# FFN rows split into fp16 halves before the transposes instead of after them

### Which function is being tuned?

```python
h = concat([cls_tok, patches @ W_proj.T + b_proj])            # (128, 197, 192)
h = h + long_conv(layernorm(h))
n = layernorm(h)
e = argmax(n @ Wg + bg)                                       # 4 experts
h = h + gelu(n @ W1[e] + b1[e]) @ W2[e] + b2[e]               # 192 -> 768 -> 192
```

### What was edited?

Before, the normalised fp32 rows were turned by four fp32 transposes. The last 128 of 192 channels were turned in the second pair, so that channels 64 to 127 were there twice; ScalarE cast the result to fp16, and VectorE then took the low halves as two differences against PSUM. Now VectorE casts the rows to fp16 as they lie, and takes the low half of channels 128 to 191 and of channels 0 to 127 as differences in SBUF; the 384 fp16 columns per row are turned by six fp16 transposes into fp16 PSUM, and one ScalarE copy of 768 columns brings them to SBUF. The normalised rows have one buffer instead of two. Each transpose waits for the row split (`x_split`), the row split of tile i+2 stands at the end of VectorE's program for tile i, and the second-layer wait in block 4 is for ScalarE's copy. The matmuls of both layers are as before.

```diff
         xt = take([4, 2, ROW])
-        xn = take([2, 2, D])
-        xT = take([2, 2 * TS], F16)
-        xTl = take([2, TS], F16)
+        xn = take([2, D])
+        xs = take([2, 3 * P], F16)
+        xT = take([2, 3 * TS], F16)
+        ident16 = take([P], F16)
...
+        xT_ps = ps[:, 7, 0:3 * TS // 2].bitcast(F16)
...
-            def split_x(i, s):
-                dve.wait_ge(xT_high, i + 1)
-                dve.tensor_tensor(xTl[:, s, :], ps[:, 7, 0:TS], xT[:, s, 0:TS], ALU.subtract).then_inc(xT_low, 1)
-
-                dve.tensor_tensor(xT[0:LOW, s, TS:2 * TS], ps[LOW:P, 7, TS:2 * TS], xT[LOW:P, s, TS:2 * TS],
-                                  ALU.subtract).then_inc(xT_low, 1)
+            def split_rows(i):
+
+                dve.wait_ge(xn_ready, i + 1)
+                wait(dve, xT_turned, i)
+                dve.tensor_copy(xs[:, :, 0:D], xn[:, :, :]).then_inc(x_cast, 1)
+                dve.wait_ge(x_cast, i + 1)
+                dve.tensor_tensor(xs[:, :, D:2 * P], xn[:, :, P:D], xs[:, :, P:D], ALU.subtract)
+                dve.tensor_tensor(xs[:, :, 2 * P:3 * P], xn[:, :, 0:P], xs[:, :, 0:P], ALU.subtract).then_inc(x_split, 1)
...
                 split_h(i, r % 2, 0)
-                if not last:
-                    split_x(i + 1, (r + 1) % 2)
...
                 split_h(i, r % 2, 4)
                 if not first:
                     output(i - 1, (r - 1) % 4, (r + 1) % 2)
+                if not (counted and i + 2 >= NT):
+                    split_rows(i + 2)
                 if counted:
                     last_wave(i, 2)
 
-            split_x(0, 0)
+            split_rows(0)
+            split_rows(1)
...
-            def norm_x(i, x_slot, s, uses):
+            def norm_x(i, x_slot, uses):
                 act.wait_ge(x_in[x_slot], 16 * uses)
-                wait(act, xT_turned, i - 1)
+                wait(act, x_split, i)
...
-                act.activation(xT[:, s, :], ps[:, 7, :], ACT.Copy).then_inc(xT_high, 1)
+                act.activation(xT[:, s, :], xT_ps, ACT.Copy).then_inc(xT_high, 1)
...
-            def turn_x(i, s):
-
-                pe.wait_ge(xn_ready, i + 1)
-                wait(pe, xT_low, 2 * i)
-                for j in range(2):
-                    pe.transpose(ps[:, 7, j * P:(j + 1) * P], xn[:, s, j, 0:P], ident[:, :])
-                    mm = pe.transpose(ps[:, 7, TS + j * P:TS + (j + 1) * P], xn[:, s, j, LOW:D], ident[:, :])
+            def turn_x(i):
+
+                pe.wait_ge(x_split, i + 1)
+                wait(pe, xT_high, i)
+                for n in range(3):
+                    for j in range(2):
+                        mm = pe.transpose(xT_ps[:, n * TS + j * P:n * TS + (j + 1) * P], xs[:, j, n * P:(n + 1) * P],
+                                          ident16)
                 mm.then_inc(xT_turned, 1)
...
                     if b == 4 and not last:
-                        pe.wait_ge(xT_low, 2 * i + 4)
+                        pe.wait_ge(xT_high, i + 2)
                     if not first:
                         layer2(i - 1, b, 1 - s, prev)
                     if b == 1 and not last:
-                        turn_x(i + 1, 1 - s)
+                        turn_x(i + 1)
```

More of the change, by code:

```diff
@@ L804, in stage_c @@
         scattered = [sem(f"scattered{s}") for s in range(4)]
+        ident_ready, x_cast, x_split = sem("ident_ready"), sem("x_cast"), sem("x_split")
         (xn_ready, xT_turned, xT_high, xT_low, g1_done, gel_done, gh_done, gs_done, y_done, z_done, o_done,
@@ L1233, in _ @@
             root(2)
-            def norm_x(i, x_slot, s, uses):
+            def norm_x(i, x_slot, uses):
                 act.wait_ge(x_in[x_slot], 16 * uses)
-                wait(act, xT_turned, i - 1)
+                wait(act, x_split, i)
                 for j in range(2):
                     row = xt[:, x_slot, j, :]
-                    a = act.activation(xn[:, s, j, :], row[:, 0:D], ACT.Identity, bias=row[:, STAT1:STAT1 + 1],
+                    a = act.activation(xn[:, j, :], row[:, 0:D], ACT.Identity, bias=row[:, STAT1:STAT1 + 1],
                                        scale=row[:, STAT0:STAT0 + 1])
@@ L1285, in tile @@
                     if b == 4 and not (isinstance(i, int) and i + 2 >= NT):
-                        norm_x(i + 2, (r + 2) % 4, r % 2, it + (r + 2) // 4 + 1)
+                        norm_x(i + 2, (r + 2) % 4, it + (r + 2) // 4 + 1)
                     if counted and b == 0:
@@ L1290, in tile @@
                         norm_unit(u + 2)
-            norm_x(0, 0, 0, 1)
-            norm_x(1, 1, 1, 1)
+            norm_x(0, 0, 1)
+            act.activation(ident16, ident[:, :], ACT.Copy).then_inc(ident_ready, 1)
+            norm_x(1, 1, 1)
             high_x(0, 0)
@@ L1360, in layer1 @@
                 o = ps[:, b % 3, 0:TS]
-                for n, (h, part, mov) in enumerate(((0, 0, xT[:, s, 0:TS]), (1, 0, xT[:, s, 0:TS]), (0, 0, xTl[:, s, :]),
+                for n, (h, part, mov) in enumerate(((0, 0, xT[:, s, 0:TS]), (1, 0, xT[:, s, 0:TS]), (0, 0, xT[:, s, 2 * TS:3 * TS]),
                                                     (0, 1, xT[:, s, TS:2 * TS]), (1, 1, xT[:, s, TS:2 * TS]))):
@@ L1422, in tile @@
                 return following
-            turn_x(0, 0)
-            pe.wait_ge(xT_low, 2)
+            pe.wait_ge(ident_ready, 1)
+            turn_x(0)
+            pe.wait_ge(xT_high, 1)
             pe.wait_ge(ready[0], 1)
```

### Where does the old version spend its time?

One profiled execution on the slowest core, in us unless ns is written; L12 is line 12 of the kernel. 1 busy time (PEld: TensorE's weight loads), 2 busy tenths in 40 slices (PEclk: granted clock), 3 DMA queues, 4 the chain that ended last, 5 costly groups with the idle time before them and its releaser, 6 DMA issues. The chain is left out here.

```text
span 1476.6 us, 44862 instructions
## 1 busy us (share of the span) xinstructions
PE 1349.9 (91%) x14198; PEld 1289.6 (87%) x14198; DVE 1143.2 (77%) x2412; ACT 843.8 (57%) x1589; POOL 604.0 (41%) x659
## 2 busy tenths in 40 slices
PE   5999999999996999652679999999999999999996
PEld 5999999999996999642669999899999899999995
DVE  3888777777777566689989988988877777777774
ACT  3666555555552333263657777566665666666662
POOL 1122122122123545236657772277777333323332
PEclk9999999999998999955579999999999999999998
DMA  9755746544522444311243332133333212121110
GB/s 292 274 198 188 280 159 217 215 155 149 195 105 77 132 130 125 114 51 61 76 148 104 100 101 64 53 102 110 105 108 95 76 58 64 56 64 60 57 61 16
DMA packets 79357, 177.06 MB, mean 120 GB/s; under 512 B 11564, under 2 KB 60190, under 8 KB 78574
## 3 DMA queue, kind: packets, MB, share of 16 engines
q1 hardware_dynamic: 54786, 123.78, 25.6%
q0 software_dynamic: 19648, 40.12, 7.9%
q10 hardware_dynamic: 4780, 11.20, 2.4%
HBM read 129.46 MB, written 46.28 MB: 119 GB/s over the span
## 5 line engine op out<-in xcount | busy, mean ns | idle before, releaser
L1363 PE MATMUL cps<-H,w1s 128*128 128x256 f16 x3060 | 434.8, 273 | 3.3 <-DVE H L1109 3.3
L1379 PE MATMUL cps<-w2s,H 128*128 x3672 | 402.4, 246 | 3.5 <-DVE H L1109 3.5
L1254 ACT ACTIVATE H<-cps,b1s 128x256 f32<-128x256 f32 x612 | 288.7, 472 | 199.6 <-PE cps L1363 185.5
L1379 PEld LDWEIGHTS cps<-w2s,H 128*128 128x128 f16 x3672 | 321.0, 98 | 19.1 <-issue 5.1
L1474 POOL DMA_INDIRECT out<-H x204 | 216.5, 1061 | 295.3 <-issue 295.0
L1363 PEld LDWEIGHTS cps<-H,w1s 128*128 x3060 | 289.7, 98 | 27.0 <-issue 4.0
L311 PE MATMUL acc<-wp,xh 128*128 128x192 f16 x1176 | 290.7, 247 | 7.0 <-DVE xl L416 3.3
L313 PE MATMUL acc<-wp,xh 128*128 128x192 f16 x1176 | 290.1, 247 | 0.0
L314 PE MATMUL acc<-wp,xl 128*128 128x192 f16 x1176 | 290.1, 247 | 0.0
L227 ACT ACTIVATE xh<-tp 128x896 f16<-128x896 f32 x168 | 154.0, 917 | 177.1 <-PE tp L294 172.5
L416 DVE TENSOR_TENSOR xl<-tp,xh 128x896 f16<-128x896 f32 x168 | 182.9, 1089 | 75.5 <-ACT xh L227 74.9
(11 more groups left out here) (187 smaller groups left out, 1985.8 us busy)
## 6 DMA issues: line engine op xcount, KB each, us to landing
xr<-x SPq DMA_DIRECT2D x84, 896.0 KB, 4.6
H<-rows SPq DMA_DIRECT2D x102, 196.0 KB, 2.6
skew<-kpad SPq DMA_DIRECT2D x48, 394.0 KB, 3.4
wsplit<-H ACTq DMA_DIRECT2D x1, 5376.0 KB, 15.7
out<-H POOLq DMA_INDIRECT x204, 2.4
rows<-H,dest POOLq DMA_INDIRECT x197
w1s<-wsplit SPq DMA_DIRECT2D x2, 1536.0 KB, 9.5
H<-w ACTq DMA_DIRECT2D x1, 2304.0 KB, 41.7
```

Of the source, the lines that this page charges most:

```text
L1254: act.activation(gel[:, b, :], ps[:, b % 3, 0:TS], ACT.Gelu, bias=b1s[:, bass.ds(NB * ex + b, 1)], scale=1 / WSCALE).then_inc(gel_done, 1)
L1363: mm = pe.matmul(o, w1s[:, h, bass.ds(ex * HID + part * W1F + b * P, P)], mov, start=(n == 0), stop=(n == 4))
L1379: mm = pe.matmul(o, g[:, s, b, t], w2s[:, h, bass.ds(ex * (NB * D) + b * D, D)], start=(b == 0 and j == 0 and n == 0), stop=(b == NB - 1 a ...
```

### How long did it take before?

| | |
|---|---|
| median of 3 runs | 1477.94 us (1477.36 to 1481.65) |
| the profiled execution | 1478.6 us, span 1476.6 us |
| PE busy | 1349.9 us, 91% of the span |
| DVE busy | 1143.2 us, 77% |
| ACT busy | 843.8 us, 57% |
| POOL busy | 604.0 us, 41% |
| mean granted TensorE clock | 0.949 of full speed |

### What was expected?

TensorE bounded the FFN tiles before; afterwards a ring through VectorE's row split would, at 7.9 us per tile. 1478 us plus 96 (some 80 tiles) and 10 (20 gate-row tiles) gave 1584; predicted 1583 us, range 1562 to 1600.

### What happened to the run time?

| | before | after |
|---|---|---|
| median | 1477.99 us (1477.36 to 1481.65) | 1583.51 us (1582.68 to 1584.98) |
| profiled span | 1476.6 us | 1583.2 us |
| PE busy | 1349.9 us, 91% | 1373.8 us, 87% |
| DVE busy | 1143.2 us, 77% | 1149.3 us, 73% |
| ACT busy | 843.8 us, 57% | 864.2 us, 55% |

What follows compares the result with a forecast made beforehand.

Steps and rivals of the forecast that it cites:

- the term for the tiles without gate rows: Some 80 FFN tiles where TensorE turns no gate rows: 1.2 us more each, 96 us in all.
- the one for the gate-row tiles: 20 tiles that also turn gate rows, period already about 8 us: +0.5 us each, 10 us in all.
- TensorE was at its limit before, and would not be after: FFN tiles: TensorE's operations stood back to back, 6.68 us per tile; afterwards its transposes wait for VectorE's row split.
- The last GELU hangs on the same tile's transposes: FFN tile: the output addition needs the last GELU, which needs this tile's own turn, so the waits close into a ring.
- The ring's length: Turn to end of output, 6.92 us less 0.1, plus 1.1 for the row split: 7.9 us, 1.2 more than before.
- 1.1 us for the row split with its handovers: VectorE per tile: cast about 0.34 us, subtractions about 0.25 and 0.4, handovers some 0.1.
- 0.1 us saved per turn: TensorE: six fp16 transposes take about 0.33 us where four fp32 ones took 0.44.
- the main term: The 96 us for some 80 tiles without gate rows, at 1.2 us each.
- VectorE's total and ScalarE's longer copy do not matter: VectorE's total work hardly changes; ScalarE's copy, longer by a half, still ends well before block 4.
- The way to the other side: Row split done before each turn, nothing waits: 101 tiles save 0.1 us each, about 1468 us; chance of faster 0.04.

### Why was the prediction right?

**The cause.** The change made the transposes of a tile wait for VectorE's row split, which stands last in VectorE's program of the tile, behind work that hangs on the last GELU. The first-layer matmuls of that GELU stand in TensorE's program behind the transposes of one period earlier. So turn, first layer, GELU, its high and low halves, output addition, row split and next turn form a ring. It takes 7.84 us in the most frequent tile where TensorE alone needed 6.68, and its length is nearly all of the 105.5 us (1477.99 to 1583.51). With the row split moved ahead of the last GELU's split, and nothing else changed, the kernel took 1477.7 us. With one more VectorE operation in the ring it took 46.5 us more, and with the same operation off the ring 0.6 us more.

**The forecast time.** 1583 us was forecast, and 1583.5 measured. The mechanism was right, but the last half microsecond is luck: the term for the tiles without gate rows was 8 us too large, the one for the gate-row tiles 4 us too small, and 4.4 us at the start were not in the sum.

- *TensorE was at its limit before, and would not be after.* Right. Before, its operations stood back to back. After, its transposes waited 94.5 us in all, in the page's row of that group, for the last subtraction of the row split.
- *The last GELU hangs on the same tile's transposes.* Right in time, wrong in its reason. The transposes ahead of it turn the next tile's rows, and it needs nothing of them; four of its tile's six first-layer blocks stand behind them in TensorE's program. The measured ring is the one that was summed. ScalarE's normalisation of rows, which was not named, also stands in it: it holds the last GELU back by an estimated 0.2 to 0.3 us, since that GELU starts 1.13 us after its matmuls and the others 0.85 to 0.94 us.
- *The ring's length, 7.9 us, 1.2 us more per tile, for 80 tiles 96 us.* From turn 30 on the period was between 7.76 and 8.15 us, most often 7.84. The last 79 tiles, all those behind the gate rows, took 88.0 us longer, 1.11 each. Their mean period was 623.4 / 79 = 7.89 us. Most of the difference is that the kernel before had some 7 us of its own stalls in this stretch (a mean period of 535.4 / 79 = 6.78 us, not 6.68), which the longer period swallowed.
- *1.1 us for the row split with its handovers.* Cast, two subtractions and the handover to TensorE measured 1389.72 - 1388.65 = 1.07 us. From the recorded end of the output addition, from which the sum counted, it was 0.99.
- *Gate-row tiles at 0.5 us each, 10 us in all.* Mis-sized: about 0.8 us each, 14.1 us over 18 periods. From turn to the start of the output addition they took 810.06 - 802.92 = 7.14 us, against 810.46 - 803.72 = 6.74 before. Of these 0.4 us, 0.16 stand before the last GELU. The rest stands behind it, where one cast took 0.61 us and most take 0.43; why it did was not tested.
- *0.1 us saved per turn.* It did not appear in the changed kernel: from the start of the transposes to the first layer's next block was 0.46 to 0.47 us, against 0.44 before. It did appear in the kernel without the wait, where the row split had been moved ahead of the last GELU's split: 0.33 us per turn. From the turn to the end of the output addition the changed kernel still took only 6.85 us, against 6.92 before, because the addition started 0.61 us after the subtraction ahead of it and before the change 0.72 us; why was not tested.
- *Left out: the first turn.* The first transposes start 3.7 us later. The row split of tile 0 now stands behind VectorE's counting work, which ended at 748.6 us, and before the change the transposes needed only normalised rows and started at 746.05. Together with 0.7 us in the next four tiles this offsets half of the surplus in the main term.
- *VectorE's total and ScalarE's longer copy do not matter.* Right. The copy took 0.81 us instead of 0.60, and in the kernel with the split moved TensorE was busy all of the 100 us from 1300 to 1400 with that copy in place.
- *The way to the other side: the split always done in time, 1468 us.* The kernel with the split moved is this case, and it took 1477.7. Its period was 6.58 us as that sentence had it, but it lost 5.6 us up to the first turn, 2.3 of which were there before any changed code ran, and 7.7 us where the tiles wait for the rows that GpSimd sends last. The sum for this case had neither.

The Trainium skill, page "Perfetto Trace Analysis", section "Identifying the Most-Contended Engine", says to optimise the engine with the highest occupancy first, and to judge TensorE by its weight loads rather than by its matmul time. By weight loads it is still TensorE here, at 80% against VectorE's 73%, and it is not the limit: no single engine is. The same page's section "Optimization Strategy" says to find the gaps between the instructions of that engine and the semaphore behind them. That leads to the cause here: the gap of 0.94 us ahead of the transposes, ended by VectorE's last subtraction of the row split.

### What carries over to other kernels?

When a step moves from behind a turn of data to ahead of it, it may take on a deadline it did not have. Follow the engine's program order from the step back to the first thing that waits for another engine, and go on from there, until you come back to the consumer or run out of waits. What merely stands behind the consumer in its engine's program counts as waiting for it. If you come back to it, add up the ring and compare it with the period of the busiest engine. The place of an operation can be worth more than its duration: 0.5 us of VectorE work cost 46.5 us or 0.6 us, by where it stood. And a loop that gets faster can give its gain back where it waits for a slower producer: with the row split moved ahead, each tile was 0.1 us faster than before the change, and the whole kernel was not (1477.7 against 1478.4 us).

### What did the runs show that I had not expected?

- In the changed kernel, back-to-back VectorE operations without a wait for each other overlap a little: the output addition is recorded at 0.55 us, and the next operation starts 0.47 us after it; a subtraction recorded at 0.29 us is followed after 0.21 us. Where a semaphore stands between (cast at 1388.65, 0.35 us, subtraction at 1389.03), the next starts 0.03 us after the end. The Trainium skill, page "VectorE: DVE Perf Modes", section "The DRAIN you can't avoid", says that a next operation which is not held starts before the pipe has emptied, and the trace agrees. The same section says that a semaphore costs nothing extra. Here the step with it was some 0.1 us longer than the step without, and the measurement decides; but no run took a semaphore out with all else equal, so the semaphore is not shown to be the reason. The kernel before has such a longer step where everything waited for had long been done: the output addition at 1314.18 started 0.03 us after the end of the subtraction ahead of it, at 1313.46 for 0.69 us.
- With the row split ahead of the output addition, but still behind the last GELU's halves, the last turn came 47.5 us sooner in the profiled execution (1507.13 against 1554.67), but the medians differ by 42.8 us. That kernel's own times spread over 5.9 us, and the profiled one was its fastest; the spread stays unexplained.
- The waiting TensorE, with 0.94 us idle in every 7.84, kept its granted clock of 1.00, the 2.4 GHz level, in every stretch from 760 to 1500 us. Where it waited 7.70 us at once, in the kernel with the row split moved ahead of the last GELU's split, the clock was 0.50 behind the wait, the 1.2 GHz level, and that period took 9.35 us instead of 6.58.
